# A macaron layer (routed feed-forward, attention, routed feed-forward): engine programs written out without loops, scores turned so that P needs no transposes, 16-bit halves for the layer norms and the q/k/v products

**Profile.** How to read it: one execution, slowest core, us unless ns; L and a number is a source line. 1 busy time by engine, 2 the same in 40 slices (tenths; PEclk the granted TensorE clock), 3 DMA queues, 4 the chain that set the end, 5 groups by cost and what they waited for, 6 DMA issues and landing times.

```text
span 1264.7 us, 27012 instructions
## 1 busy us (share of the span) xinstructions
PE 1202.0 (95%) x8120; PEld 744.7 (59%) x8120; DVE 914.3 (72%) x1962; ACT 574.3 (45%) x1086; POOL 548.1 (43%) x652
## 2 busy tenths in 40 slices
PE   4788899999999999999999999999999999999998
PEld 2344456666666665665666566666665656666665
DVE  6787866677888897788778877878777655554444
ACT  3353543333455554555454545555645433333332
POOL 3343433555555554554455455545333333333222
PEclk9899999999999999999999999999999999999999
DMA  6021200000000000000000000000000000000000
GB/s 230 19 85 66 83 17 1 1 1 0 1 1 2 1 2 1 0 0 0 0 0 0 0 0 0 0 1 6 5 6 1 5 5 5 5 5 5 4 4 21
DMA packets 10047, 18.62 MB, mean 15 GB/s; under 512 B 2176, under 2 KB 6784, under 8 KB 9984
## 3 DMA queue, kind: packets, MB, share of 16 engines
q1 hardware_dynamic: 9840, 17.79, 4.2%
q10 hardware_dynamic: 144, 0.01, 0.0%
HBM read 15.70 MB, written 2.10 MB: 14 GB/s over the span
## 4 chain that ended last, share of the span: by engine, by line
PE 54%; issue 17%; DVE 14%; ACT 6%; POOL 5%; DVEq 2%; DMA 0%; ACTq 0%; POOLq 0%
PE U L216 16%; PE G L216 16%; PE YB L242 12%; PE BC L242 4%; ACT room L505 3%; POOL HS L909 2%; DVE X L603 2%; DVE MX L738 2%; ACT TS L462 2%; DVE TS L577 1%; DVE PR L638 1%; DVE NB L743 1%; PE BB L395 1%; PE BC L371 1%; DVE MXW L659 1%
## 5 line engine op out<-in xcount | busy, mean ns | idle before, releaser
L909 POOL TENSOR_TENSOR HS<-H,HS 128x512 f16<-128x512 f32 x256 | 303.4, 1185 | 500.5 <-ACT HS L469 500.5
L216 PE MATMUL U<-XS,W 128*128 128x512 f16 (+1 forms) x1536 | 379.5, 383 | 1.6 <-DVE W L685 1.6
L216 PE MATMUL G<-XS,W 128*128 128x512 f16 (+1 forms) x1536 | 377.3, 382 | 1.7 <-DVE W L685 1.5
L577 DVE SCALAR_TENSOR_TENSOR TS<-TS,G 128x512 f32<-128x512 f32 x256 | 175.3, 685 | 248.2 <-ACT TS L462 246.5
L469 ACT ACTIVATE HS<-H 128x512 f16<-128x512 f32 x256 | 162.9, 636 | 326.4 <-DVE H L584 321.9
L242 PE MATMUL YB<-W,HS 128*128 (+1 forms) x2340 | 290.2, 273 | 21.4 <-DVE X L603 18.1
L462 ACT ACTIVATE TS<-G,TSC 128x512 f32<-128x512 f32 x256 | 176.0, 687 | 266.0 <-PE U L216 265.1
L242 PEld LDWEIGHTS YB<-W,HS 128*128 128x128 f16 x2340 | 222.9, 98 | 86.0 <-DVE X L603 30.6
L216 PEld LDWEIGHTS U<-XS,W 128*128 (+1 forms) x1536 | 151.5, 99 | 187.9 <-issue 9.6
L216 PEld LDWEIGHTS G<-XS,W 128*128 (+1 forms) x1536 | 147.5, 99 | 130.1 <-DVE W L685 2.9
L584 DVE SCALAR_TENSOR_TENSOR H<-TS,U 128x512 f32<-128x512 f32 x256 | 175.6, 686 | 25.8 <-DVE TS L577 22.4
(11 more groups left out here) (180 smaller groups left out, 1235.4 us busy)
## 6 DMA issues: line engine op xcount, KB each, us to landing
room<-in_gate SPq DMA_DIRECT2D x7, 512.0 KB, 3.2
room<-in_up SPq DMA_DIRECT2D x7, 512.0 KB, 3.3
room<-in_down SPq DMA_DIRECT2D x7, 512.0 KB, 3.2
X<-in_x SPq DMA_DIRECT2D x4, 512.0 KB, 10.2
out_y<-X SPq DMA_DIRECT2D x16, 128.0 KB, 1.7
W<-in_gate SPq DMA_DIRECT2D x1, 512.0 KB, 7.4
W<-in_up SPq DMA_DIRECT2D x1, 512.0 KB, 8.1
W<-in_down SPq DMA_DIRECT2D x1, 512.0 KB, 8.8
```

The costliest lines, as they stand in the source:

```text
L216: mm = eng.matmul(bank[:, :], W[:, e, wl, j, k * I + m * P:k * I + (m + 1) * P], XS16[:, xpar(n), xl, k, :, :].rearrange('p a b -> p (a b) ...
L577: eng.scalar_tensor_tensor(TS[:, i % 2, :], TS[:, i % 2, :], 1.0, GB[i % 2][:, :], ALU.add, ALU.mult).then_inc(L['v_ff'].sem, 1)
L909: eng.tensor_tensor(HS[:, h, 1, m, :], H32[:, i % 2, :], HS[:, h, 0, m, :], ALU.subtract).then_inc(L['g_ff'].sem, 1)
```

**Starting point.**

| what | value |
|---|---|
| time, median of 3 runs | 1266.1 us (1261.82 to 1273.21) |
| the profiled execution's own time | 1266.46 us |
| its span | 1264.7 us |
| TensorE busy | 1202.0 us (95%), 8120 products and transposes |
| TensorE weight loads busy | 744.7 us (59%) |
| VectorE busy | 914.3 us (72%) |
| ScalarE busy | 574.3 us (45%) |
| GpSimd busy | 548.1 us (43%) |
| mean granted TensorE clock | 0.994 |

**Computes.**

```python
def ffn(x):                            # x: 2048 tokens x 256
    probs = softmax(x @ router_w.T)    # 8 experts
    w = top_p_weights(probs, 0.9)      # sorted, kept while the sum is within 0.9
    out = 0
    for e in range(8):
        g = silu(x @ gate_w[e].T)      # 256 -> 512
        u = x @ up_w[e].T
        out = out + ((g * u) @ down_w[e].T) * w[:, e:e + 1]
    return out

def attn(x):                           # 8 sequences of 256 tokens
    q, k, v = x @ Wq.T + bq, x @ Wk.T + bk, x @ Wv.T + bv   # 16 heads, 4 KV heads, 16 wide
    q, k = rope(rms_norm(q)) * q_gain, rope(rms_norm(k))
    p = softmax(where(causal, q @ k.T / 4, -inf))
    return (p @ v) @ Wo.T + bo

x = x + 0.5 * ffn(layernorm(x))
x = x + attn(layernorm(x))
x = x + 0.5 * ffn(layernorm(x))
```

**Patch.**

- The loops over steps are gone: each engine's program is written out over 512 slots, eight to a unit (gate and up products in one, down products in the next), and every wait is on a constant.
- The order of the units is new: for the first four experts, blocks 0 and 1 follow one another with the same expert. An expert is prepared every 11 or 12 slots, into alternating staging buffers.
- A first pass computes scores with queries on the partitions, half a tile of heads at a time on half of the array's rows, only for the row maxima. The negative maxima are written as two 16-bit columns of q, q is transposed a second time, and a second pass computes the scores with keys on the partitions, the maximum already subtracted, by products on half of the array's rows. P then needs no transposes.
- One exponential covers a bank of 512 columns. The low half of P is made by GpSimd from SBUF, no longer by VectorE from PSUM.
- The layer norms' outputs are split into 16-bit halves before they are transposed; the weights for q, k and v are scaled and split; the router's weights are split into three bf16 parts.

Functions that only move with this are left out below.

```diff
-RANGES = {'pre': (3, 3), 'fp': (4, 31), 'wp': (3, 7), 'ff': (4, 35), 'ap': (8, 23), 'qk': (9, 24), 'a3': (10, 25), 'hd': (12, 27), 'pw': (13, 28), 'os': (14, 29), 'op': (15, 30), 'st': (24, 35)}
-CUTS = sorted({n for a, b in RANGES.values() for n in (a, b + 1) if n >= 4} | {5, 7})
-RUNS = list(zip(CUTS, CUTS[1:]))
...
+PAIRED = 4
+UNITS = [(0, b, e) for e in range(PAIRED) for b in (0, 1)]
+UNITS += [(0, b, e) for b in (0, 1) for e in range(PAIRED, E)]
+UNITS += [(0, b, e) for b in (2, 3) for e in range(E)]
+UNITS += [(1, b, e) for b in range(NB) for e in range(E)]
+NU = len(UNITS)
+NK = 4 * NU
+SLOTS = 8 * NU
+BY_EXPERT = 16
+NEW = [min(j for j, u in enumerate(UNITS) if u[2] == e) for e in range(E)]
+BEGIN = {(a, b): min(j for j, u in enumerate(UNITS) if u[:2] == (a, b)) for a in (0, 1) for b in range(NB)}
+END = {(a, b): max(j for j, u in enumerate(UNITS) if u[:2] == (a, b)) for a in (0, 1) for b in range(NB)}
+PREP = [-99, 0, 12, 24, 36, 47, 58, 69, 82]
+PER = 9
+BATCH = 4 * PER
+FIRST = 138
+ITEM = [FIRST + PER * i for i in range(NI)]
...
+QTP2 = by_tile(125, 136, BATCH + 12, BATCH + 33)
+MAXP, MAXS = ([], [])
+OUTP = [FIRST + BATCH * (t // 2 + 1) + (5, 14)[t % 2] for t in range(NT - 2)] + [ITEM[-1] + 9, ITEM[-1] + 13]
+FTP = [-99] * BT + [4 + c for c in range(BT)] + [98 + 3 * c for c in range(BT)] + [FIRST + 14, FIRST + 14, FIRST + 23, FIRST + 23]
+FTP += [FIRST + BATCH * (t // 2 + 1) + 23 for t in range(NT - 2)] + [OUTP[-1] + 8, OUTP[-1] + 8]
+ROUTE = [3, 9, 112, FIRST + 25] + [FIRST + BATCH * (2 * b + 2) + 25 for b in range(NB - 1)] + [FTP[-1] + 2]
...
-        def steps(eng, body):
-            for a, b in RUNS:
-                if b - a == 1:
-                    body(a, active(a))
-                else:
-                    with eng.Fori(a, b) as n:
-                        body(n, active(a))
...
-        def pe_pt(eng, n, act, it):
-            for b, bank in enumerate((BA, BB, BC)):
-                if b == 0:
-                    eng.wait_ge(*L['g_hd'].at(n, f'k{it}.0'))
-                elif b == 1:
-                    eng.wait_ge(*L['a_hd'].at(n, f'e{it}.7'))
-                else:
-                    eng.wait_ge(*L['g_hd'].at(n, f'k{it}.1'))
-                if b:
-                    eng.wait_ge(*L['a_hd'].at(n, f'e{it}.7'))
-                elif it:
-                    eng.wait_ge(*L['a_rt'].at(n, 'ex'))
-                elif 'ap' in act:
-                    eng.wait_ge(*L['a_ap'].at(n, 'xt'))
-                else:
-                    eng.wait_ge(*L['a_xt'].at(n, 'xt'))
-                for g in range(G):
-                    mm = eng.transpose(bank[:, g * P:(g + 1) * P], P32[:, b, g, :], ident[:, :])
-                mm.then_inc(L['p_hd'].sem, 1)
...
-        def dve_pl(eng, n, it, bs):
-            for b in bs:
-                eng.wait_ge(*L['a_hd'].at(n, f'h{it}.{b}'))
-                eng.tensor_tensor(PL[:, b, :, :].rearrange('p a b -> p (a b)'), (BA, BB, BC)[b][:, :], PH[:, b, :, :].rearrange('p a b -> p (a b)'), ALU.subtract).then_inc(L['v_hd'].sem, 1)
...
+        def pe_gu(eng, k):
+            j, m = divmod(k, 4)
+            a, b, e = UNITS[j]
+            if m == 0 and BEGIN[a, b] == j:
+                eng.wait_ge(*L['a_fc'].at(BT * (a * NB + b) + BT - 1, 'xs'))
+            eng.wait_ge(*L['v_h'].at(k - 2, 'h'))
+            for jj, bank in ((0, GB[k % 2]), (1, UB[k % 2])):
+                if m == 0 and NEW[e] == j:
+                    eng.wait_ge(*L['a_w'].at(e, f'hi{jj}'))
+                for q, (wl, xl, kk) in enumerate(((0, 0, 0), (0, 1, 0), (0, 0, 1), (0, 1, 1), (1, 0, 0), (1, 0, 1))):
+                    if m == 0 and NEW[e] == j and q == 4:
+                        eng.wait_ge(*L['v_lo'].at(e, f'lo{jj}'))
+                    mm = eng.matmul(bank[:, :], W[:, e, wl, jj, kk * I + m * P:kk * I + (m + 1) * P], flat(XS16[:, b % 2, xl, kk, :, :], 'cq'), start=q == 0, stop=q == 5)
...
+        def pe_lg(eng, r, s):
+            (s1_read if r < 3 else s2_read)(eng, s)
+            if r == 0:
+                eng.wait_ge(*L['g_rw'].at(0, 'b3'))
+            eng.wait_ge(*L['a_fc'].at(BT * r + BT - 1, 'xs'))
+            for c in range(BT):
+                for q, (hl, kk) in enumerate(((0, 0), (0, 1), (1, 0), (1, 1))):
+                    mm = eng.matmul(logits(r)[:, c * 3 * E:(c + 1) * 3 * E], XS16[:, r % 2, hl, kk, c, :], flat(RWB[:, kk, :, :], 'se'), start=q == 0, stop=q == 3)
...
+        def pe_qkv(eng, t, s):
+            s2_read(eng, s)
+            if t == 0:
+                eng.wait_ge(*L['v_wq'].at(0, 'lo'))
+            eng.wait_ge(*L['a_ac'].at(t, 'xt'))
+            q = 0
+            for kk in range(KD):
+                for xl, wl in ((0, 0), (0, 1), (1, 0)):
+                    mm = eng.matmul(S2[:, 0:QKVW], XTA[:, xl, kk, :], WQ16[:, wl, kk, :], start=q == 0, stop=q == 5)
+                    q += 1
+            mm.then_inc(L['p_qk'].sem, 1)
...
+        def pe_max(eng, n, s):
+            t, j = MAXP[n]
+            s0_read(eng, s)
+            s1_read(eng, s)
+            eng.wait_ge(*L['a_qc'].at(t, 'q'))
+            eng.wait_ge(*L['a_kc'].at(t, 'k'))
+            if t == 0:
+                eng.wait_ge(s_i2, 3)
+            keys = QKT[:, t // 2 % 2, :, H // 2:, :]
+            rows = lambda h: slice(64 * h, 64 * h + 64)
+            if t % 2 == 0:
+                for q in range(4):
+                    kv = 2 * j + q // 2
+                    for h, bank in ((0, S0), (1, S1)):
+                        eng.matmul(bank[:, q * P:(q + 1) * P], QT1[rows(h), 2 * kv + q % 2, :], keys[rows(h), 0, kv, :], start=q == 0, stop=False, skip_group_check=True, tile_position=(64 * h, 0))
+                for bank in (S0, S1):
+                    mm = eng.matmul(bank[:, :].rearrange('p (g k) -> p g k', g=G), ident16[:, :], MB[:, :].unsqueeze(1).broadcast_to([P, G, P]), start=False, stop=True, skip_group_check=True)
...
+        def pe_qtp2(eng, t, s):
+            s0_read(eng, s)
+            eng.wait_ge(*L['v_mm'].at(t, 'm2'))
+            for q in range(H // 2):
+                mm = eng.transpose(S0[:, :].bitcast(F16)[:, q * P:(q + 1) * P], flat(QS[:, t % 2, 2 * q:2 * q + 2, :, :], 'hsc'), ident16[:, :])
+            mm.then_inc(L['p_q2'].sem, 1)
...
+        def pe_scores(eng, i, s):
+            b, kv = divmod(i, 4)
+            qk = QKT[:, b % 2, :, :, :]
+            lane = L['p_sc']
+            s0_read(eng, s)
+            s1_read(eng, s)
+            s2_read(eng, s)
+            eng.wait_ge(*L['a_q2'].at(2 * b + 1, 'q'))
+            def part(bank, kt, qt, h):
+                r = slice(64 * h, 64 * h + 64)
+                return eng.matmul(bank[:, h * 2 * P:(h + 1) * 2 * P], qk[r, kt, H // 2 + kv, :], qk[r, qt, 2 * kv:2 * kv + 2, :], start=(bank is S0) == (h == 0), stop=False, skip_group_check=True, tile_position=(64 * h, 0))
+            part(S0, 0, 0, 0).then_inc(L['p_s0'].sem, 1)
+            part(S1, 0, 1, 1).then_inc(L['p_s0'].sem, 1)
+            part(S2, 1, 1, 1).then_inc(L['p_s0'].sem, 1)
+            eng.wait_ge(*L['p_s0'].at(i, 'b1'))
+            part(S1, 0, 1, 0).then_inc(lane.sem, 1)
+            eng.wait_ge(*L['p_s0'].at(i, 'a0'))
+            part(S0, 0, 0, 1).then_inc(lane.sem, 1)
+            eng.wait_ge(*L['p_s0'].at(i, 'c1'))
+            part(S2, 1, 1, 0).then_inc(lane.sem, 1)
...
+        def pe_slot(eng, s):
+            if s % 2 == 0:
+                pe_gu(eng, s // 2)
+            elif s > 8:
+                pe_y(eng, (s - 9) // 2)
+            for e in due(PREP, s, 5):
+                pe_wt(eng, e, s)
+            for e in due(PREP, s, 7):
+                pe_wb(eng, e)
+            for i in due(ITEM, s):
+                pe_scores(eng, i, s)
+            for i in due(ITEM, s, 7):
+                pe_pv(eng, i, s)
+            for t in due(QKVP, s):
+                pe_qkv(eng, t, s)
+            for t in due(QTP2, s):
+                pe_qtp2(eng, t, s)
+            for t in due(ATP, s):
+                pe_atp(eng, t, s)
+            for n in due(MAXS, s):
+                pe_max(eng, n, s)
+            for t in due(QTP, s):
+                pe_qtp(eng, t, s)
+            for t in due(KTP, s):
+                pe_ktp(eng, t, s)
+            for t in due(OUTP, s):
+                pe_op_tp(eng, t, s)
+            for t in due(OUTP, s, 2):
+                pe_op_mm(eng, t)
+            for f in due(FTP, s):
+                pe_ftp(eng, f, s)
+            for r in due(ROUTE, s):
+                pe_lg(eng, r, s)
...
+        def act_exp(eng, i, c):
+            blk, bank = {'a': (0, S0), 'b': (1, S1), 'c': (2, S2)}[c]
+            if c == 'b':
+                if i:
+                    eng.wait_ge(*L['g_pl'].at(i - 1, 'c'))
...
+        def dve_mm(eng, t):
+            lane = L['v_mm']
+            mx = flat(MXN[:, :, :, :], 'kgh')
+            eng.wait_ge(*L['p_qt'].at(t, 'q'))
+            eng.wait_ge(*L['v_mp'].at(MAXN[t], 'b'))
+            eng.tensor_copy(QS[:, t % 2, :, 3, 0], mx).then_inc(lane.sem, 1)
```

(194 more changed lines are left out.)

1562 lines of the change are left out of this document (677 added, 885 removed), and 3 rows, old and new, of the table L.

**Forecast.** The prediction took TensorE to bound the kernel almost throughout. From 1266 us it took 35 in the attention, 22 at the start and 5 between attention steps, giving about 1204 us, range 1160 to 1250 us.

**Outcome.** The kernel now needs 3.2% less time.

| | before | after |
|---|---|---|
| time, median | 1264.6 us (1261.8 to 1273.2, 4 runs) | 1226.5 us (1223.5 to 1226.5, 4 runs) |
| span of the profiled execution | 1264.7 us | 1224.7 us |
| TensorE busy | 1202.0 us, 8120 | 1165.3 us, 8315 |
| VectorE busy | 914.3 us, 1962 | 796.2 us, 1571 |
| ScalarE busy | 574.3 us | 578.0 us |

The ratio is 0.968, 95% interval 0.963 to 0.973: the kernel is 38 us faster. The forecast of 1204 us was 22 us too far, inside its range.

A forecast was written before the change was run, and what follows sets the result against it.

The forecast's parts named there:

- perhaps 5 us more between the attention steps: TensorE's idle time between attention steps: perhaps 5 us of it should go, besides 22 us at the start.
- Attention 35 us less: Attention steps: P's transposes go, second scores, maxima pass and second turning of q come; 35 us less in all.
- TensorE bounds the kernel almost throughout: Whole kernel: TensorE sets the time, busy 129.74 of 133 us in attention, 100.00 of 100 us late in feed-forward.
- The price of a transpose: Attention: twelve fp32 transposes of P for each of 32 items go, worth 58 us at most.
- Half-array products side by side: Attention: if the two half-array products run side by side, up to 20 of the 28 us of added products comes back.
- The start, 22 us of idle time less: Behind the first 30 us: two blocks per expert double preparation time, so about 22 of TensorE's 27 us idle go.
- The rival for a slower kernel: Attention steps: GpSimd's low halves of P stop TensorE 5 us in each of 16, about 1284 us; slower given 0.09.

**Why the forecast held and where its steps went wrong.**

The forecast was 1204 us (1160 to 1250), faster, by 35 us in the attention, 22 us at the start and 5 us between the steps. The time is 1226.5 us. Direction and range held, but in part by luck: 28.5 of the 38 us gained come from a part of the change to which the forecast gave next to nothing. What the rest gives beside it, some 10 us, would have left the kernel at about 1255 us, outside the range (an estimate from the two measured times).

**The main cause of the gain is the removal of the loops.** The kernel before, with its loops written out and nothing else changed, took 1236.5 us instead of 1265.0: 28.5 of the 38 us. With the loop written out on VectorE alone it took 1248.1 us, 17 us less, so by the medians more than half of it lay in VectorE's program. (Putting loops into the changed kernel was not tried.) The step that failed is the one that gave the loops nothing beyond "perhaps 5 us more between the attention steps". It looked for their cost in TensorE's idle time at a step's turn. The cost lay at waits within the steps, on the engines that TensorE waits for. In 113 of 256 places a VectorE operation began 0.2 us after the end of the one it needed, against 0.034 us without loops; between the two stood a register operation, which computed the value of the next wait. A step is two units of the feed-forward, and a unit one block with one expert, 64 in all. Every such place lay in one of the 19 steps that ran in a loop, none in the 13 that the kernel before had already written out. A looped step in the midst of the attention took 43.5 us and takes 41.5 without the loop; the two steps behind these, which were always written out, took 41.3 and 40.0 us in both kernels. A looped step of feed-forward alone took 31.2 us in both: TensorE had no idle time there for the late starts to lengthen. The chain of waits gave "issue" 17% of the span. That share doesn't convert one to one (17% would be 215 us; removing the loops gave 28.5), but it named the suspect.

The Trainium skill says in "Runtime: NRT & Kernel Launch", section "Instruction fetch mechanics", that a taken branch whose target is not among the two pages of instructions at hand stalls the engine until the page is fetched, one reason why kernels prefer full unrolling where possible. The measured gain agrees with the advice; the traces put part of the loss at waits, and no run here tells how much a fetch after a branch costs.

**Attention 35 us less, "TensorE bounds the kernel almost throughout": wrong in mechanism.** The attention lies between units 16 and 52 of the 64. The products outside the feed-forward did shrink, by 44 us, or by some 37 if the waits among products on half of the array count with them. But a product's time was taken as the kernel's time. Leaving out 31 us of P's transposes gave 4 us in the kernel with loops and 6 us in the one without. In the kernel with loops TensorE then waited for VectorE's accumulations instead (35.4 us in all, from 18.1). TensorE busy 129.74 of 133 us was read as "only TensorE counts"; VectorE, busy 107.63 of 133, had a chain of nearly the same length behind it. Between units 16 and 52 the change brought 35.6 us. That this is just the 35 us of the forecast is luck: the written-out loops alone give 21.3 of them. The remaining 14.3 us are what is left when 40 us of products go and 25.5 us of idle time come (33 and 19 by the other count). That the change got 14 us there where the removal of transposes alone got 9 in the same stretch of the kernel without loops (721.3 to 711.8 us) has more than one possible reason, VectorE's 118 us less of busy time over the kernel among them; no run separates them.

**The price of a transpose: too high.** The forecast took up to 0.152 us each, from busy time. The starts lie 0.109 us apart, so all 384 transposes of P hold TensorE for 42 us, not 58. This alone explains 16 us of products, but not the result, since products weren't what bound.

**Half-array products side by side, "up to 20 us of that comes back": only some 4.** From start to start, the pass for the maxima, the second scores and the second turning of q hold TensorE 60 us, where the old scores held it 36; that is 24 us more, where 28 were forecast without any gain from pairs. Two products on different halves of the array do start 3 to 4 ns apart, and such a pair of 256 columns takes 0.116 us. But the second scores are a pair, a single, a wait for the pair's end, a pair and a single: 0.695 us for six, against 0.654 us for six at 0.109 us in a row. In the maxima's pass four products of 256 columns take 0.325 us instead of 0.436. The last product before one on the full array takes 0.202 us rather than 0.116. This is in line with the Trainium skill, "TensorEngine Tiling (Array Packing)", section "Key Properties": tiles run in parallel, and switching the tiling mode drains the engine.

**The start, 22 us of idle time less: near in size by the time, short in idle time, mixed in cause.** Up to unit 8 the kernel gained 20.7 us, 17.7 of them idle time; in the windows from 30 to 165 us, from which the forecast took its 27 us of idle time, 16.4 are left, so 10.8 went. The kernel before without loops is 7.7 us shorter up to unit 8 (182.5 us against 190.2), the rest of the change takes off 13 us more. Of the 7.7 us some 3 are the loops': the same start, loops and all, took 4.4 us less in a kernel that differed only in the attention, where TensorE ran at half clock once for 3.4 us instead of four times. Without the pairing, the changed kernel took 1252.6 us and idled 27 us more in units 0 to 8; so the new order of preparation needs the pairing. Unpaired, with its steps pulled together to one expert every eight slots, these units took 177.4 us, longer than the 161.4 of the old order without loops.

**Not forecast: what the new order costs later.** Units 8 to 16 take 146.0 us where the old order without loops took 133.2, and the last twelve units 198.2 where it took 194.6. That is 16 us given back, mostly as idle time: 11.3 us in units 8 to 16 where there was 0.8, and 1.9 us behind unit 52 where there was 0.1. In units 8 to 16 the new order begins the attention of the first tiles, and TensorE's waits there stand at their transposes and at the down products; no run moved that work elsewhere. All told, against the kernel before without loops, the rest of the change is worth 10 us (1236.5 to 1226.5).

**The rival for a slower kernel, GpSimd's low halves of P stopping TensorE: did not occur in that form.** They came as priced (96 at 1.16 us, GpSimd 670 us busy instead of 548), but all of TensorE's waits that the trace puts down to GpSimd come to 3.9 us. The queue that was late is VectorE's: with the reductions for the maxima cut to 16 keys a head, the changed kernel took 1213.4 us, 13 us less, 10 of them in the attention. GpSimd acts through that queue. The two small operations that write the maxima into q took VectorE 0.20 and 0.23 us in most places, and up to 1.03 and 1.11 us where a GpSimd operation was under way as they began. No run tells what this costs the kernel.

**What to carry to other kernels.**

When an engine is busy 97% of a stretch, find out what stands right behind it before you price what you take off: here the second chain was so close that 31 us less work was worth 4. Read the "issue" share of the chain of waits; where it is large and the kernel has loops with waits that depend on the step, write the loop of the engine that the others wait for out and time it, before any rebuilding. If some steps are already written out, compare them with the looped ones in the trace first. A change of many parts should be split by experiment, since the part that looks like bookkeeping may be the one that pays.

**What the runs showed of the hardware that was not expected.**

- Writing the loops out, at the same instructions of work, was worth 28.5 of 1265 us, although VectorE's own branches took only 0.7 us between units 16 and 52 (12 of them). What showed at the waits was a register operation before a wait: the next VectorE operation began 0.19 us or more after the end of the one it needed, instead of 0.034 us.
- A product on half of the array shares it with one on the other half almost perfectly (two starts 4 ns apart, 0.116 us for both), but going back to the full array cost some 0.09 us a time.
- A VectorE operation that begins while a GpSimd operation is under way can be held until that one ends. In the kernel after, the copy of 16 elements a partition into q took 0.20 to 0.21 us 10 times of 16 and 0.65 to 1.03 us six times, the subtraction behind it 0.23 us 11 times and 0.62 to 1.11 us five times. All the long ones began within a GpSimd operation and ended 0.06 to 0.09 us behind it.
- A float32 transpose of 128 columns holds TensorE for 0.109 us, as long as 256 columns of 16-bit operands.
- The granted clock fell in the start of the kernel after, to 0.80 of full speed between 30 and 65 us (0.90 before), after the stretch in which TensorE was busy 13 of 30 us. It was at half, the lower of its two levels (1.2 and 2.4 GHz), for 13.6 us in two stretches.
